# The last expert steps' transfers issued by SyncE instead of ScalarE

### Which function is being tuned?

```python
x = x + gnn(layernorm(x), ...)                       # segment sum over 106,250 edges, relu
n = layernorm(x)
top2, idx = top_k(n @ gate_w + gate_b, 2)            # 16 experts
h = relu(n @ w1[e] + b1[e])                          # 256 -> 512
o = h @ w2[e] + b2[e]                                # 512 -> 256
y = n + sum(softmax(top2) * o[idx])
x = x + layernorm(y) * gamma + beta
```

### What does the change do?

Behind the last tile, SyncE issues the four transfers of each step: the rows of s+2, the second weights of s, the store of the result of s-3, the first weights of s+2. ScalarE there keeps only its copy of the turned rows and its relu, and its relu gets a wait on `yo_ready`. SyncE and ScalarE each read a step's word once and keep it in a register for its later uses. SyncE's block stands ahead of its loads for the last stage (`load_pair`), which it used to issue while the last steps ran.

```diff
@@ sync
+            words = {}
+
+            def word_of(s):
+                if s not in words:
+                    words[s] = sp.value_load(moe_t[0:1, s:s + 1], min_val=0, max_val=MAX_WORD)
+                return words[s]
...
+            sp.wait_ge(moe_ready, len(BUILDS))
+            for s in range(MIXED_STEPS, STEPS + RING):
+                if s + 2 < STEPS:
+                    i, t = needed_build(s + 2)
+                    sp.wait_ge(moe_ready, i + 1)
+                    for k in range(2):
+                        sp.wait_ge(sent[k], 16 * (t + 1))
+                    sp.wait_ge(xdT_done, s)
+                    sp.dma_start(xd[(s + 2) % RING][:, :], disp_d[bass.ds(row_of(s + 2), P), :]
+                                 ).then_inc(xd_loaded[(s + 2) % RING], 16)
+                sp.wait_ge(yo_ready, s - RING + 1)
+                if s < STEPS:
+                    sp.dma_start(w2_s[s % RING], w2_cat[bass.ds(expert_of(s), P), :]).then_inc(w2_loaded[s % RING], 16)
+                sp.dma_start(y_d[bass.ds(row_of(s - RING), P), :], yo[s % RING][:, :]).then_inc(yo_stored[s % RING], 16)
+                if s + 2 < STEPS:
+                    sp.wait_ge(hT_ready, s)
+                    sp.dma_start(w1_s[(s + 2) % RING], w1_cat[bass.ds(expert_of(s + 2), P), :]
+                                 ).then_inc(w1_loaded[(s + 2) % RING], 16)
+
             sp.wait_ge(agg_done, TILES)
             sp.wait_ge(pair_stored, 16 * TILES)
             for t in range(E_BUFS):
@@ scalar
+            words = {}
+
             def word_of(s):
-                return act.value_load(moe_t[0:1, s:s + 1], min_val=0, max_val=MAX_WORD)
+                if s not in words:
+                    words[s] = act.value_load(moe_t[0:1, s:s + 1], min_val=0, max_val=MAX_WORD)
+                return words[s]
...
             def relu(s):
                 act.wait_ge(mm1_done, s + 1)
+                if s >= RING:
+                    act.wait_ge(yo_ready, s - RING + 1)
...
+            def keep_rows(s):
+                act.wait_ge(xdT_done, s + 1)
+                s_.copy(xdT[s % RING][:, :, :].rearrange("p k n -> p (k n)"), xdT_p[:, 0:2 * P]
+                        ).then_inc(xdT_ready, 1)
+
...
-            for s in range(MIXED_STEPS, STEPS + RING):
-                step(s)
+            for s in range(MIXED_STEPS, STEPS + 1):
+                if s < STEPS:
+                    keep_rows(s)
+                relu(s - 1)
```

More of the change, by code:

```diff
@@ L509, in load_pair, with row_of, expert_of @@
                 sp.dma_start(pr_e[i], pair_d[t * P:(t + 1) * P, :]).then_inc(pr_loaded[i], 16)
+            words = {}
[3 more added lines that the diff above has]
+                return words[s]
+            def row_of(s):
+                return sp.snap((word_of(s) >> 4) * P, min_val=0, max_val=TRASH)
+            def expert_of(s):
+                return sp.snap((word_of(s) & (EXPERTS - 1)) * P, min_val=0, max_val=(EXPERTS - 1) * P)
+            sp.wait_ge(moe_ready, len(BUILDS))
[16 more added lines that the diff above has]
+                                 ).then_inc(w1_loaded[(s + 2) % RING], 16)
             sp.wait_ge(agg_done, TILES)
@@ L728, in relu @@
                 last.then_inc(hT_ready, 1)
+            def keep_rows(s):
+                act.wait_ge(xdT_done, s + 1)
+                s_.copy(xdT[s % RING][:, :, :].rearrange("p k n -> p (k n)"), xdT_p[:, 0:2 * P]
+                        ).then_inc(xdT_ready, 1)
             def step(s):
[L731 to L736, removed]
+                keep_rows(s)
+                load_rows(s + 2)
                 if s >= RING:
                     store_y(s - RING)
-                if s < STEPS:
-                    load_w2(s)
-                if 1 <= s <= STEPS:
+                load_w2(s)
+                if s >= 1:
                     relu(s - 1)
[L743 to L746, removed]
+                    act.wait_ge(hT_ready, s)
+                load_w1(s + 2)
             act.wait_ge(xn_stored[0], 16 * len(range(0, X_GROUPS, X_RING)))
```

### What does the profiler show before the change?

How to read it: one execution, slowest core, us unless ns; L and a number is a source line. 1 busy time by engine, 2 the same in 40 slices (tenths; PEclk the granted TensorE clock), 3 DMA queues, 4 the chain that set the end, 5 groups by cost and what they waited for, 6 DMA issues and landing times. The chain is left out here.

```text
span 1708.9 us, 33746 instructions
## 1 busy us (share of the span) xinstructions
PE 1318.1 (77%) x8412; PEld 1177.1 (69%) x8412; DVE 858.2 (50%) x3792; ACT 307.0 (18%) x907; POOL 1045.2 (61%) x1082
## 2 busy tenths in 40 slices
PE   3688777877899999999998999999898777664000
PEld 2357666666788898889888888888887666664000
DVE  5624554555455556555655565555555100001888
ACT  3310000000011121211121111111111322221000
POOL 3447777777777777777777777777773000002775
PEclk9888888788899999999999999999999999998555
DMA  4564444444678778777777887787777878775786
GB/s 137 161 208 135 130 136 120 133 136 136 215 231 251 248 245 260 249 250 247 257 250 249 249 258 259 239 261 242 245 241 228 263 240 251 246 248 170 230 251 195
DMA packets 192317, 371.56 MB, mean 217 GB/s; under 512 B 43842, under 2 KB 117496, under 8 KB 192120
## 3 DMA queue, kind: packets, MB, share of 16 engines
q10 hardware_dynamic: 82068, 185.20, 33.0%
q0 software_dynamic: 49728, 135.86, 27.0%
q1 hardware_dynamic: 60324, 48.27, 9.2%
HBM read 300.38 MB, written 68.40 MB: 216 GB/s over the span
## 5 line engine op out<-in xcount | busy, mean ns | idle before, releaser
L563 POOL DMA_INDIRECT rows_all<-xn_d,idx_h x784 | 756.3, 965 | 254.6 <-issue 234.6
L1355 PE MATMUL bank<-hot_all,rows_all 128*128 128x128 f32 x3136 | 400.3, 282 | 23.2 <-DMA rows_all<-xn_d,idx_h 18.7
L1355 PEld LDWEIGHTS bank<-hot_all,rows_all 128*128 128x128 f32 x3136 | 374.8, 194 | 35.6 <-DMA rows_all<-xn_d,idx_h 16.7
L1454 PE MATMUL bank<-w_all,hT_all 128*128 128x256 f32 x904 | 226.4, 395 | 60.1 <-ACT hT_all L726 57.7
L603 POOL DMA_INDIRECT xnT_all<-y_d,slot_all x98 | 97.6, 996 | 269.4 <-DMA y_d<-yo 239.9
L1443 PE MATMUL bank<-xdT,w_all 128*128 128x128 f32 x1808 | 234.1, 286 | 0.0
L1454 PEld LDWEIGHTS bank<-w_all,hT_all 128*128 128x128 f32 x904 | 168.3, 196 | 87.1 <-ACT hT_all L726 65.7
L1443 PEld LDWEIGHTS bank<-xdT,w_all 128*128 128x128 f32 x1808 | 225.5, 203 | 0.1
L1002 DVE SCALAR_TENSOR_TENSOR hot_all<-iota_n,dw_h 128x128 f32<-128x128 f32 x784 | 218.4, 346 | 5.7 <-issue 0.5
L1399 PE MATMUL bank<-bas,zts 128*128 128x256 f32 x784 | 196.6, 409 | 0.0
L726 ACT ACTIVATE hT_all<-bank,w_all 128x128 f32<-128x128 f32 x452 | 128.9, 368 | 335.1 <-issue 214.3
(11 more groups left out here) (215 smaller groups left out, 1343.8 us busy)
## 6 DMA issues: line engine op xcount, KB each, us to landing
w_all<-w_in ACTq DMA_DIRECT2D x113, 640.0 KB, 4.7
w_all<-w_in ACTq DMA_DIRECT2D x113, 514.0 KB
xd<-disp_d ACTq DMA_DIRECT2D x113, 128.0 KB
y_d<-yo ACTq DMA_DIRECT2D x113, 128.0 KB
rows_all<-xn_d,idx_h POOLq DMA_INDIRECT x784, 4.6
pair_d<-pair ACTq DMA_DIRECT2D x49, 256.0 KB, 2.6
xnT_all<-pair_d SPq DMA_DIRECT2D x49, 256.0 KB, 4.1
disp_d<-zeros SPq DMA_DIRECT2D x46, 256.0 KB
```

Of the source, the lines that this page charges most:

```text
L563: g.indirect_dma_start(out=rows[k], out_offset=None, in_=xn_d, in_offset=bass.IndirectOffsetOnAxis(ap=idx_h[t % IDX_RING][:, k:k + 1], axi ...
L1355: last = mm(windowed(h, at), rows_[:, h * P:(h + 1) * P], hot_.rearrange("p (b n) -> p b n", b=BASES), start=start, stop=stop, skip_group_ ...
L1454: last = mm(y_p[:, 0:D], hT[s % RING][:, f, :], w2_s[s % RING][:, f * D:(f + 1) * D], start=(f == 0), stop=(f == 3))
```

### What were the times without the change?

| | before |
|---|---|
| time, median of 3 runs (lowest to highest) | 1710.47 us (1709.56 to 1711.12) |
| the profiled execution's own time | 1710.74 us |
| its span in the profile | 1708.9 us |
| PE busy | 1318.1 us (77%) |
| ACT busy | 307.0 us (18%) |
| DVE busy | 858.2 us (50%) |
| POOL busy | 1045.2 us (61%) |
| DMA, mean of the span | 217 GB/s |

### What did the forecast say?

ScalarE's instruction stream was taken as the bound before, the DMA engines after: 39 steps times 0.95 us saved, 37 us, less 1 to 2 us at the last stage's seam. Forecast 1675 us, between 1662 and 1690.

### Faster or slower?

Faster: a run takes 4.6% less time than it did.

| | before | after |
|---|---|---|
| median (lowest to highest) | 1710.01 us (1708.78 to 1711.12), 4 runs | 1631.31 us (1630.34 to 1632.46), 4 runs |
| span of the profiled execution | 1708.9 us | 1628.6 us |
| PE busy | 1318.1 us (77%) | 1289.7 us (79%) |
| DMA, mean of the span | 217 GB/s | 228 GB/s |

The ratio of after to before is 0.9538 (95% interval 0.9527 to 0.955), 79 us less.

What follows compares the result with a forecast made beforehand.

Steps and rivals of the forecast that it cites:

- ScalarE's stream bounds the steps before: 39 steps behind the last tile: ScalarE's instructions set the 5.79 us step, four issues of about 1.1 us among them.
- The DMA engines end at about 310 GB/s, and become the bound at 4.85 us a step: Changed steps behind the last tile: full share gives about 310 GB/s and 4.6 us; 4.85 us expected, saving 37 us.
- TensorE needs 4.0 to 4.4 us a step: Steps behind the last tile: TensorE's work, 4.0 to 4.4 us a step, is among the next bounds after the change.
- SyncE keeps up with four issues and one word: Changed steps: SyncE needs about 0.45 us for one word and four times 0.6 us, some 2.9 us, beside the others.
- The rings let the loads run more than two steps ahead, so no landing is waited for: Changed steps: loads run more than two steps ahead through the rings, so neither issue nor landing should be waited for.
- The late pair loads cost 1 to 2 us: Seam to the last stage: SyncE's first pair loads, issued behind the last store, give back an estimated 1 to 2 us.
- Words read once in the mixed stage are worth nothing, because TensorE bounds that stage: Mixed stage: reading words once on ScalarE should gain nothing, since TensorE bounds that stage.
- The strongest way to the other side: Rival: 247 GB/s is all these transfers get, the step stays near 5.8 us, late pair loads make it 1712 us.

### Why was the prediction wrong?

**The main cause of the measured outcome.** Before, ScalarE's instruction stream set the step behind the last tile: four transfer issues of about 1.1 us each, of which more than half was reading and unpacking the step's word again, beside a relu of 1.14 us and a copy of 0.37 us. The change took that stream out of the way twice, and the step fell from 5.89 us on the mean to 3.73 us, where TensorE runs without a gap: it is busy in 60.00 of the 60 us from 1400 us, and with half of the weight bytes left out the step is 3.73 us still. The 39 steps with their run-in and run-out took 79.7 us less, and the kernel 79 us less. With the word readings alone made once, and ScalarE issuing all as before, the kernel took 1642.0 us; with SyncE issuing but each word read at each use it took 1675.4 us. The kernel before took 1710.1 us beside them. The gains, 68 and 35 us, don't add up to more than 79 us, because TensorE's 3.73 us stops both.

**ScalarE's stream bounds the steps before.** Right, and shown by the 68 us that came from shortening that stream alone, with each word read once and every transfer still issued by ScalarE. The step was taken as 5.79 us; every fourth or so takes 6.08, and the mean is 5.89, which is worth 4 us in 39 steps.

**The DMA engines end at about 310 GB/s, and become the bound at 4.85 us a step.** This is the step that failed. It divided 247 GB/s by the share of 0.80, as if the rate grew in proportion to the share. With half of both products left out, the same transfers ran at 406 GB/s with a share of 1.03, 3.53 us in most steps; that is their end. Taking 4.85 for 3.73 us is 39 times 1.12, 44 us, and the prediction missed by 1675 less 1631, 44 us. That the two agree to the microsecond is partly luck: the 4 us by which the steps before were taken too short, and the shorter first and last steps, cancel. The 4.85 us also lay 0.25 us above the 4.6 us that 310 GB/s gave, with no row for it, which is 10 of the 44 us. The share overstates how full the engines are when they run short of work. The same transfers, 1.44 MB a step, in four kernels (60 us from 1400 us):

| what issues them | GB/s | share | rate divided by share |
|---|---|---|---|
| ScalarE, word at each use (before) | 247 | 0.80 | 309 |
| SyncE, word at each use | 300 | 0.93 | 323 |
| ScalarE, word once | 359 | 1.00 | 359 |
| SyncE, word once (the change) | 388 | 1.02 | 380 |

The trace of before held the right number. Its records of single packets show, for rows of 5,120 bytes in the 100 us from 1400 us, a median of 196 ns, but the slowest tenth begins at 381 ns; after the change (100 us from 1350 us) the median is 199 and the slowest tenth begins at 208 ns. The same for rows of 4,112 bytes: median 160 ns in both, the slowest tenth from 385 before and from 160 after. 5,120 bytes in 196 ns on 16 engines is 418 GB/s, and all packets of a step at their medians add up to 3.6 us on 16 engines, against the 3.53 us measured.

The long packets fill the share without saying that the engines can do no more. Before, they sit mostly at a transfer's start: of its 128 rows of 5,120 bytes the first 16 took 487 ns on the mean and the others 219 ns; after the change it is 252 and 204 ns. They don't go with the distance of the issues as such. With half of the weight bytes left out and the issues as close together as after the change, the share is 0.81 at 229 GB/s, and of the rows, now 2,560 bytes, the slowest tenth begins at 258 ns with a median of 102. What that kernel and the kernel before have in common is that the engines run short of work: fewer than 12 packets are in progress for 30% of the time before and for 29% with the half weights, and never after the change. What delays a packet there wasn't tested.

**TensorE needs 4.0 to 4.4 us a step.** Too much: it needs 3.73 us, and 3.73 us again with half of the weight bytes gone. The estimate took busy time from stretches in which TensorE paused in each step. At granted clock 1.00 that gave 3.95 us, because products that follow each other without a pause overlap at their ends (1.95, 1.89 and 0.38 us are 4.22 us of records in a step of 3.73). The upper end came from a stretch at granted clock 0.94, with 44.92 of 60 us busy. This term wasn't the sum's bound, but it is the second that was mis-sized: with the end of the DMA engines right, it alone would have held the sum at 1642 to 1658 us.

**SyncE keeps up with four issues and one word.** Right. Between 1350 and 1450 us it waits 15.9 us in 27 steps for the relu, 0.6 us a step, so its own stream takes about 3.1 of 3.73 us; 2.9 was predicted.

**The rings let the loads run more than two steps ahead, so no landing is waited for.** Right in the outcome: TensorE's weight loads wait 1.0 us in 27 steps for the rows. It is closer than was said. The rows are asked for 1.7 steps ahead, issued at 1424.19 us for the turning at 1430.53 us; and with each word read at each use, or with half of both products left out, TensorE does wait for the rows.

**The late pair loads cost 1 to 2 us.** Nothing to be seen. SyncE's loads of rows for the last stage, now behind the last store, are issued from 1486.25 us, 2.1 us ahead of the first gather, and VectorE's first mixing starts 7.4 us behind that gather rather than 4.2. But the gathers follow each other just as before, and from the first of them to the end it is 140.3 us against 140.8.

**Words read once in the mixed stage are worth nothing, because TensorE bounds that stage.** Nothing is to be seen: the first copy behind the last tile starts within 0.1 us of where it did, though the same mark differs by up to 5.5 us among kernels that run the mixed stage with few or no differences, so some microseconds could hide. The reason given isn't borne out: from 300 to 1330 us of the trace after, the chain of waits has GpSimd's gathers of the edges' rows as its largest line, 30.2%, and TensorE's lines make up about as much together.

**The strongest way to the other side,** that 247 GB/s was all these transfers get, fell: with each word read once and ScalarE issuing all as before, its own queue moved 359 GB/s.

### What carries over to other kernels?

A sequencer's stream has a length of its own that busy time doesn't show: count the issues, register readings and waits of one round, and look first for what is done again without need. Here keeping a value in a register gave 68 us, and moving the transfers to an idle sequencer 11 us more; taken in the other order the two gave 35 and 44 us. An engine's limit is not its rate divided by its busy share in a stretch where it is fed in pieces; take the time of its typical packet or instruction when the next follows at once (here the median packet, 418 GB/s against 406 measured), and judge the bound after the change from that. When two parts of a change shorten one stream, measure each alone: what they give together ends at the next bound.

### What did the runs show of the hardware?

- With half of both products left out, the sixteen DMA engines moved 406 GB/s between DRAM and SBUF on one core, nine tenths of it towards SBUF, with rows of 1, 4 and 5 KB and transfers of 128 to 640 KB from a single issuing queue, in f32. The share can read above 1 (1.03).
- With each word read once, the rate with ScalarE's queue (359 GB/s) lies below that with SyncE's (388 GB/s), but the steps are 4.01 and 3.73 us on the mean and move the same bytes, so the lengths of the steps account for it. The Trainium skill, page DMA: Bandwidth & Descriptors, section Issuing engines are not separate DMA queues, says that issuing from several engines "will only save the time on the sequencer it takes to initiate the DMA, which is usually small relative to the DMA itself". These runs agree with the first half: what was saved is sequencer time. They don't with "small": before the change four issues with their readings took 4.3 of 5.79 us, while the bytes need 3.53 us.
- Reading a word from SBUF into a register and unpacking it costs an issuing sequencer about 0.6 to 0.7 us: with each word read at each use SyncE's issues come 1.14 to 1.26 us apart, and with words kept those that wait for nothing come 0.43 to 0.54 us apart.
- A transfer issue can itself stretch when the queue is busy: with words read once on ScalarE, the store's issue took 0.48 and 0.61 us in two rounds that follow each other, against 0.37 us in the kernel before. That the full queue is the reason is argued from the share of 1.00, not shown.
